# DeepFM kernel: five fields of every block on TensorE instead of seven or eight

### What is the reference?

```python
sp_emb = emb_tables[fidx, sp_input]                 # 2048 x 26 x 32
lin_vals = lin_tables[fidx, sp_input, 0]
lin_output = ds_input @ lin_w.T + lin_b + jnp.sum(lin_vals, axis=1, keepdims=True)
s = jnp.sum(sp_emb, axis=1)
bi_pooled = 0.5 * (s * s - jnp.sum(sp_emb * sp_emb, axis=1))
x = jnp.concatenate([bi_pooled, ds_input], axis=1)  # 2048 x (32 + 13)
h = jax.nn.relu(x @ w1.T + b1)                      # 256
h = jax.nn.relu(h @ w2.T + b2)                      # 128
out = jax.nn.sigmoid(h @ fw.T + fb + lin_output)
```

### What was edited?

Every block now has five fields on TensorE, so there are 20 jobs and 21 gathers for each tile, 336 in all. The sums of tiles 0 to 13 are assigned to jobs evenly, the last of them to job 19. Only blocks 0 and 1 have their layers between the matmuls of jobs (18 and 19); block 2's layers come after the last job, then tile 14 is squared and summed, then come the layers of tiles 12 to 14, then the last tile's.

```diff
--- before.py
+++ after.py
@@ -35,7 +35,7 @@
     TB = 4
     N = TB * P
     BLOCKS = TILES // TB
-    PEF = [MMF - 1, MMF - 1, MMF - 1, MMF]
+    PEF = [MMF] * BLOCKS
     GF = [F - PEF[t // TB] for t in range(TILES)]
     GMAX = max(GF)
 
@@ -72,8 +72,10 @@
 
     CASTS = {FIRST_OF[f - 1] + g: (f, g) for f in range(1, MMF) for g in range(PIECES)}
 
-    TILE_AT = {2 * t + 2: t for t in range(12)}
-    TILE_AT[26], TILE_AT[27], TILE_AT[28] = 12, 13, 14
+
+    PACED = TILES - 2
+    TILE_AT = {-(-(t + 1) * NJ // PACED) - 1: t for t in range(PACED)}
+    assert len(TILE_AT) == PACED
     LAST = TILES - 1
     SPLIT = GF[LAST] - 3
 
@@ -88,8 +90,9 @@
 
     TURN, L1A, L1B, L2, L3 = range(5)
     AT = {(0, 3): TURN, (1, 5): L1A, (2, 1): L1B, (2, 6): L2, (3, 4): L3}
-    HIDDEN = {LAST_OF[m] + 2: m for m in range(BLOCKS - 1)}
-    assert len(HIDDEN) == BLOCKS - 1 and max(HIDDEN) == NJ - 1
+    HIDDEN = {LAST_OF[m] + 2: m for m in range(BLOCKS) if LAST_OF[m] + 2 < NJ}
+    SHOWN = len(HIDDEN)
+    assert SHOWN == BLOCKS - 2
     COLS = [slice(0, N)] * 3 + [slice(0, N - P), slice(N - P, N)]
     BLOCK = [0, 1, 2, 3, 3]
 
@@ -436,6 +439,9 @@
                     dve.wait_ge(gathered[t % RING], gathered_until(t))
                     sum_rows(t, t, 0, GF[t])
             sum_pick_squares(BLOCKS - 1)
+            make_x(SHOWN)
+            dve.wait_ge(gathered[(LAST - 1) % RING], gathered_until(LAST - 1))
+            sum_rows(LAST - 1, LAST - 1, 0, GF[LAST - 1])
             make_x(BLOCKS - 1)
             dve.wait_ge(gathered[LAST % RING], gathered_until(LAST) - 16 * (GF[LAST] - SPLIT))
             sum_rows(LAST, LAST, 0, SPLIT)
@@ -561,7 +567,9 @@
                 if j in TILE_AT:
                     square_tile(TILE_AT[j])
             square_picks(BLOCKS - 1)
-            for m in (BLOCKS - 1, BLOCKS):
+            for m in range(SHOWN, BLOCKS + 1):
+                if m == BLOCKS - 1:
+                    square_tile(LAST - 1)
                 if m == BLOCKS:
                     act.wait_ge(gathered[LAST % RING], gathered_until(LAST) - 16 * (GF[LAST] - SPLIT))
                     square_rows(LAST, LAST, 0, SPLIT)
@@ -670,6 +678,11 @@
                             else:
                                 layer1(m, step - L1A)
             pe.wait_ge(picked, PAIRS)
+            turn_block(2)
+            layer1(2, 0)
+            layer1(2, 1)
+            layer2(2)
+            layer3(2)
             pe.wait_ge(picks_reduced, 2 * BLOCKS)
             for t in range(LAST - 3, LAST):
                 last = turn(BLOCKS - 1, t, [t])
@@ -698,7 +711,7 @@
     B = sp.shape[0]
     F, C, E = emb.shape
     H1, H2 = w1.shape[0], w2.shape[0]
-    P, M = 128, 8
+    P, M = 128, 5
     J, CHUNKS = 14, 7
     zero = np.zeros((1, H1), w1.dtype)
     one = np.ones((1, 1), w1.dtype)
```

### What does the profiler show before the change?

One profiled execution on the slowest core, in us unless ns is written; L12 is line 12 of the kernel. 1 busy time (PEld: TensorE's weight loads), 2 busy tenths in 40 slices (PEclk: granted clock), 3 DMA queues, 4 the chain that ended last, 5 costly groups with the idle time before them and its releaser, 6 DMA issues.

```text
span 410.8 us, 4905 instructions
## 1 busy us (share of the span) xinstructions
PE 382.9 (93%) x1758; PEld 326.4 (79%) x1758; DVE 325.1 (79%) x305; ACT 216.1 (53%) x341; POOL 293.3 (71%) x310
## 2 busy tenths in 40 slices
PE   3989999999999999999999999999999889998275
PEld 2878888888888888888888888888888757685222
DVE  6799996989699797989879796988969976672711
ACT  5986836465663636665463647656365553222122
POOL 5777777777777777777777777777777777777600
PEclk9999999999999999999999999999999999999555
DMA  8733363324532373223732263323622222223200
GB/s 225 201 56 28 26 188 26 27 26 98 113 18 28 27 185 30 26 26 36 167 29 26 27 166 49 27 15 26 189 14 12 16 13 15 15 14 14 13 2 0
DMA packets 16897, 22.98 MB, mean 56 GB/s; under 512 B 6084, under 2 KB 15958, under 8 KB 15961
## 3 DMA queue, kind: packets, MB, share of 16 engines
q0 software_dynamic: 9600, 5.09, 22.9%
q1 hardware_dynamic: 7272, 17.58, 13.5%
HBM read 22.60 MB, written 0.04 MB: 55 GB/s over the span
## 4 chain that ended last, share of the span: by engine, by line
PE 88%; DVE 7%; issue 2%; ACT 2%; DMA 1%; DVEq 0%; ACTq 0%
PE cand L591 40%; PE cand L592 40%; PE bank_b L622 1%; PE bank_b L615 1%; PE cand L622 1%; PE cand L615 1%; DVE picks L348 1%; DVE pick_sums L360 1%; DVE masked L343 1%; DVE sums L368 1%; PE bank_b L604 1%; PE bank_b L629 1%; DVE gates L323 1%; PE bank_b L630 1%; DMA idx_raw<-sparse 1%
## 5 line engine op out<-in xcount | busy, mean ns | idle before, releaser
L274 POOL DMA_INDIRECT rows<-table,row_idx x300 | 292.3, 974 | 94.1 <-issue 90.8
L591 PE MATMUL cand<-high,gates 128*128 128x462 f32 x812 | 307.8, 379 | 2.1 <-issue 1.7
L592 PE MATMUL cand<-low,gates 128*128 128x462 f32 x812 | 304.0, 374 | 0.0
L591 PEld LDWEIGHTS cand<-high,gates 128*128 128x128 f32 x812 | 154.1, 190 | 25.0 <-issue 6.8
L592 PEld LDWEIGHTS cand<-low,gates 128*128 128x128 f32 x812 | 153.8, 189 | 20.0 <-issue 2.2
L348 DVE TENSOR_REDUCE picks<-masked 128x66 f32<-128x924 f32 x58 | 110.9, 1912 | 2.0
L343 DVE TENSOR_TENSOR masked<-cand,mask 128x924 f32<-128x924 f32 x58 | 64.8, 1117 | 54.8 <-PE cand L592 54.8
L456 ACT CAST bank_a<-codes 128x512 f32<-128x512 f16 x28 | 16.5, 591 | 129.9 <-DVE gates L323 129.9
L470 ACT ACTIVATE gates<-distance,one 128x512 fp32r<-128x512 bf16 x116 | 76.9, 709 | 0.0
L462 ACT ACTIVATE distance<-codes,minus_key 128x512 bf16<-128x512 f16 x112 | 74.2, 710 | 0.0
L323 DVE TENSOR_SCALAR gates<-bank_a,key_of 128x512 fp32r<-128x512 f32 x87 | 59.8, 740 | 0.0
(11 more groups left out here) (79 smaller groups left out, 92.7 us busy)
## 6 DMA issues: line engine op xcount, KB each, us to landing
stage<-tabs SPq DMA_DIRECT2D x7, 1617.0 KB
rows<-table,row_idx POOLq DMA_INDIRECT x300, 3.2
codes<-codes_dram SPq DMA_DIRECT2D x28, 128.0 KB, 3.2
stage<-tabs SPq DMA_DIRECT2D x7, 231.0 KB, 4.4
idx_raw<-sparse SPq DMA_DIRECT2D x1, 208.0 KB, 2.5
w_sb<-w2t SPq DMA_DIRECT2D x1, 128.0 KB
xT<-dense_rows SPq DMA_DIRECT2D x1, 120.0 KB
w_sb<-w1x SPq DMA_DIRECT2D x1, 80.0 KB
```

What stands on the lines that cost most here:

```text
L274: pool.indirect_dma_start(out=rows[t % RING][:, g * W:(g + 1) * W], out_offset=None, in_=table[:, :], in_offset=bass.IndirectOffsetOnAxis( ...
L591: nc.tensor.matmul(to, gate, high[f % 2][:, k, :], start=(k == 0), stop=False)
L592: last = nc.tensor.matmul(to, gate, low[f % 2][:, k, :], start=False, stop=(k == CHUNKS - 1))
```

### How fast was the old version?

| | before |
|---|---|
| time, median of 3 (lowest to highest) | 412.85 us (412.23 to 414.36) |
| profiled execution: its time | 412.55 us |
| its span | 410.8 us |
| PE busy | 382.9 us (93%) |
| PE weight loads busy | 326.4 us (79%) |
| DVE busy | 325.1 us (79%) |
| ACT busy | 216.1 us (53%) |
| POOL (GpSimd) busy | 293.3 us (71%) |
| granted TensorE clock, mean | 0.969 |
| chain that ended last | PE 88%, DVE 7%, issue 2%, ACT 2%, DMA 1% |
| HBM read | 22.60 MB |

### What happened to the run time?

Run time went up by 6.9%.

| | before | after |
|---|---|---|
| time, median of 10 (lowest to highest) | 414.38 us (412.23 to 415.80) | 442.28 us (440.89 to 444.41) |
| ratio, 95% interval | | 1.0687 (1.0657 to 1.0716) |
| profiled execution: time, span | 412.55, 410.8 us | 444.24, 442.4 us |
| PE, DVE, ACT, POOL busy | 382.9, 325.1, 216.1, 293.3 us | 307.2, 239.2, 157.7, 325.9 us |
| granted TensorE clock, mean | 0.969 | 0.823 |

The kernel became 6.9% slower. Three engines are busy for 20 to 27% less time; the fourth, GpSimd, is busy for 11% more and sets the end. TensorE's 504 matmuls fewer (1,254 for 1,758) took only 75.7 us off its busy time, since those that are left took longer: 0.231 us of busy time each in the stretch from 50 to 350 us, against 0.211 before, at a granted clock of 0.85 against 1.00.

A forecast was written before the change was run, and what follows sets the result against it. The gather stream alone sets the end: last start 432.3 + landing 3.2 + last chain 8.2 = 443.7 us span; 1.75 us of timing over span gives 445.5, a half-clock tail 445.8 us, range 442.5 to 449.5.

The forecast's parts named there:

- the gathers alone set the end: GpSimd's gather stream after the change: 36 more gathers at 1.25 us move the last start from 387.26 to 432.3 us.
- less work on the other engines does not quicken the gathers: Gather pitch: the same 1.25 us stands near the end, where DVE was idle 7.42 us, so lighter DVE doesn't quicken it.
- The strongest alternative: Load causes the 0.30 us gather idle; it shrinks to 0.20, time about 411 us; faster in all given 0.02.
- some 117 us of work: TensorE: 9 of 29 jobs removed, some 13 us each, with as much DVE and ACT work.
- The spreading buys nothing and costs nothing: Tiles' sums over jobs: spreading can't buy time back; a tile takes 26 us of gathers against 19 us of jobs.
- Block 3's layers are hidden: At the end: tile 14 lands near 409 us; layers take some 15 us, done before the last tile lands.
- the gathers' 45.0 us: Gather stream: 36 added gathers x 1.25 us, moving the last start from 387.26 to 432.3 us.
- landing: After the last gather's start: its rows land 3.2 us later.
- chain to the end: Last tile's own chain, from its square at 402.62 to the span's end at 410.8 us: 8.2 us.
- The few tenths added for a TensorE at half clock in the tail: Tail of the kernel after: TensorE at half clock adds a few tenths, taking the time from 445.5 to 445.8 us.

### Why was the prediction right?

The forecast was 445.8 us, slower by 8%, with a range of 442.5 to 449.5. The kernel after took 442.28 us, 6.9% above 414.38. Direction, cause and nearly all of the size were right; the median lies 0.2 us under the range, the lowest run at 440.89, the profiled one, 444.24, inside.

**The main cause, that the gathers alone set the end: right, and shown.** The change adds 36 indirect gathers to a stream that GpSimd issues without a gap, one start every 1.25 us, and this stream now ends last. (A few gathers take longer, so that the mean from start to start is 1.28 us before and 1.27 after.) Four measurements enclose it:

| | 20 jobs on TensorE | 29 jobs on TensorE |
|---|---|---|
| 300 gathers | 400.02 us | 414.40 us (the kernel before) |
| 336 gathers | 442.28 us (the kernel after) | 444.83 us |

Down the left column 36 gathers cost 42.3 us, down the right one 30.4 us; across, nine jobs fewer are worth 14.4 us in the upper row and 2.6 us in the lower. The 2.6 us can't be put down to the jobs, though: with 336 gathers, 20 jobs and 560 of their matmuls left out, which is still less work for TensorE, the kernel took 444.81 us (443.55 to 446.27), no less than with 29 jobs. The two streams run side by side and the later one counts. Read along its own path, the change first wins 14.4 us and then loses 42.3, together the 27.9 us that were measured.

**That less work on the other engines does not quicken the gathers: right.** Between 50 and 350 us DVE's busy time fell from 255 to 172 us and the number of gathers went from 236 to 237. Leaving out 560 of the 1,254 matmuls as well left it at 237, and the time did not fall (444.81 against 442.28 us). The strongest alternative, that the 0.30 us between two gathers come from the load of the others and shrink to 0.20, is refuted: they are 0.30 or 0.31 us in every kernel run here. The forecast had some 117 us of work leave TensorE, and as much DVE and ACT work with them; busy time fell by 75.7 us on TensorE, 85.9 on DVE and 58.4 on ACT. No term of the sum hung on that.

**The spreading buys nothing and costs nothing: right.** With the tiles' sums spread evenly over the 29 jobs of the kernel before, and nothing else changed but tile 14 summed after the last job, the time was 414.02 against 414.40 us, ratio 0.9992 (0.9968 to 1.0015).

**Block 3's layers are hidden: right.** Tile 14 was read at 408.10 us (forecast: near 409), the layers' result was out at 423.0. From the last gather's start to the last square 3.57 us remained of 15.36. This is the 12 us by which the loss stayed below the 43.5 us of added gathers.

**The term that was mis-sized: the gathers' 45.0 us.** The forecast moved the last start by 36 pitches of 1.25 us; it moved by 43.50 us. Nearly all gathers have that pitch in both kernels, but some take longer than 0.945 us, the median in both, and before there was more of that: 292.3 - 300 x 0.945 = 8.8 us, after 324.8 - 336 x 0.945 = 7.3 us. The duration rows of the kernel before, then of the kernel after (ns, min/median/max):

```profile
L274 POOL DMA_INDIRECT rows<-table,row_idx x300: 940/945/1967, 4.8 to 387.3; - x150
```

```profile
L277 POOL DMA_INDIRECT rows<-table,row_idx x336: 940/945/2002, 4.8 to 430.8; - x168
```

The forecast named no such excess and so took it as unchanged; it fell by the 1.5 us that are missing. In the kernel before 26 gathers took more than 0.97 us, the last of them at 348 us; in the kernel after 16 did, the last at 271 us. Why there are fewer was not tested. It is no fixed saving: with the 20 jobs kept, 36 gathers moved the last start by 43.85 us, and with the 29 jobs kept by 44.42 us. With the other terms, landing 3.57 for 3.2 and chain to the end 8.07 for 8.2, the span came to 442.4 against the 443.7 forecast. The few tenths added for a TensorE at half clock in the tail were a misreading of the kernel before: its granted clock there was already 0.50 (402.6 to 409 us), as it is in the kernel after (0.50 from 434 to 442 us), and the last chain took 8.18 us before and 8.07 after. The other half of the distance to the median has no term in the sum: the profiled execution lay 1.96 us above the median of its kernel, in a range of 3.5 us from lowest to highest run. A range of the forecast that counted this scatter downwards would have held the median.

### What carries over to other kernels?

When two streams run side by side, price each at its own pitch to its own end, tail included, and move work only as far as the slack between the two ends. Here, before the change, the gathers had landed at 390.5 us and needed 8.2 us more, 398.7 in all, while the span ended at 410.8: 12 us of slack, some ten gathers, and the change added 36. The kernel with 300 gathers and nine jobs fewer shows that end directly: its span was 398.3 us. A stream that shows "70% busy" with nothing but "issue" in its gaps is full, and its true price is the distance from start to start, 1.25 us here, not the 0.94 us of its bar.

### What was unexpected in the hardware?

The gathers' pitch is insensitive to everything these runs varied: 1.25 us with DVE busy for 255 or for 171 of 300 us, with TensorE's granted clock over the long stretch at 1.00, 0.85 or 0.70, with 56 or 35 GB/s of DMA traffic. What sets the 1.25 us, GpSimd itself or the DMA queue behind it, no run here varied: every gather had the same form. Only single gathers are stretched, up to 2.0 us in the two main kernels and up to 2.4 us in the others, in all by 8.8 us in the kernel before and 7.3 us in the kernel after. They are not scattered: with 300 gathers and 20 jobs, every nineteenth gather from the 87th to the 182nd took 1.6 to 2.4 us. Why they are stretched was not tested.

TensorE's granted clock over the long stretch was 1.00 in the kernel before, where TensorE never paused, and 0.85 in the kernel after, where it stood waiting for DVE between jobs. The time did not follow it: at 0.70, with 560 matmuls left out, the profiled execution took 444.25 us against 444.24, and TensorE waited there for gathered rows by way of DVE.
